# The skip term of a state-space stage: a diagonal matmul in the place of a VectorE operation

**Profile.** How to read it: one execution, slowest core, us unless ns; L and a number is a source line. 1 busy time by engine, 2 the same in 40 slices (tenths; PEclk the granted TensorE clock), 3 DMA queues, 4 the chain that set the end, 5 groups by cost and what they waited for, 6 DMA issues and landing times. The chain is left out here.

```text
span 4278.3 us, 56849 instructions
## 1 busy us (share of the span) xinstructions
PE 3176.0 (74%) x13088; PEld 2088.0 (49%) x13088; DVE 3209.0 (75%) x6899; ACT 2256.1 (53%) x4306; POOL 2557.9 (60%) x2867
## 2 busy tenths in 40 slices
PE   3268888888888888863480499998999899821594
PEld 2133434434434334423360178777777788721473
DVE  5549989999999999988463177877877878864364
ACT  2245545555555555531370277877877777700573
POOL 3335555555555555546551587887887877537463
PEclk6578889998998999885695599999999999955897
DMA  4533333333333333323353100000000000021465
GB/s 150 176 103 96 96 96 95 106 103 97 109 102 95 96 106 96 92 95 100 122 173 106 34 1 12 5 9 13 5 9 7 10 8 3 6 63 48 162 205 201
DMA packets 219485, 343.38 MB, mean 80 GB/s; under 512 B 31165, under 2 KB 163191, under 8 KB 212760
## 3 DMA queue, kind: packets, MB, share of 16 engines
q1 hardware_dynamic: 149612, 238.52, 19.0%
q10 hardware_dynamic: 51628, 82.65, 5.3%
q0 software_dynamic: 17920, 18.79, 1.5%
HBM read 218.15 MB, written 125.45 MB: 80 GB/s over the span
## 5 line engine op out<-in xcount | busy, mean ns | idle before, releaser
L787 POOL TENSOR_TENSOR mb_dbu<-mb_du,mb_bb 128x375 f32<-128x375 f32 x1024 | 935.3, 916 | 730.0 <-DVE mb_hs L868 627.6
L636 PE MATMUL mb_py<-mb_hc,mb_ident 128*128 128x375 f32 x2048 | 946.4, 567 | 223.5 <-DVE mb_hc L860 117.3
L749 ACT ACTIVATE mb_da<-mb_dt,mb_a_neg 128x375 f32<-128x375 f32 x1024 | 585.6, 575 | 648.1 <-DVE mb_hs L868 619.7
L636 PEld LDWEIGHTS mb_py<-mb_hc,mb_ident 128*128 128x128 f32 x2048 | 376.0, 210 | 535.3 <-DVE mb_hc L860 336.2
L2055 POOL TENSOR_TENSOR at_pr<-at_pr,at_gs 125x750 f32<-125x750 f32 x384 | 552.3, 1438 | 30.2
L860 DVE TENSOR_TENSOR mb_hc<-mb_hs,mb_cb 128x375 f32<-128x375 f32 x1024 | 533.7, 522 | 45.2 <-PE mb_cb L625 44.6
L868 DVE TENSOR_TENSOR_SCAN mb_hs<-mb_da,mb_hs,mb_dbu 128x375 f32<-128x375 f32 x512 | 507.0, 990 | 45.8 <-ACT mb_da L749 45.4
L868 DVE TENSOR_TENSOR_SCAN mb_hs<-mb_da,mb_dbu 128x375 f32<-128x375 f32 x512 | 474.4, 929 | 18.4 <-issue 11.6
L1974 DVE TENSOR_REDUCE at_mx<-at_sc 125x1 f32<-125x750 f32 x384 | 357.5, 931 | 156.4 <-PE at_sc L1760 155.7
L1966 DVE TENSOR_TENSOR at_plo<-at_pt,at_phi 125x375 fp32r<-125x375 f32 x768 | 384.0, 541 | 72.0 <-ACT at_phi L1861 65.0
L1772 PE MATMUL at_pt<-at_ident,at_pr 125*125 125x125 f32 x2304 | 355.7, 289 | 29.7 <-DVE at_plo L1966 15.7
(11 more groups left out here) (238 smaller groups left out, 5962.7 us busy)
## 6 DMA issues: line engine op xcount, KB each, us to landing
mb_bb<-brow SPq DMA_DIRECT2D x128, 750.0 KB, 5.1
f_w<-wsp SPq DMA_DIRECT2D x50, 1024.0 KB, 5.1
xs<-mb_zero ACTq DMA_DIRECT2D x32, 1560.0 KB
wsp<-tok_whl SPq DMA_DIRECT2D x32, 512.0 KB, 4.0
f_xr<-xs SPq DMA_DIRECT2D x50, 260.0 KB, 2.7
n_h<-h SPq DMA_DIRECT2D x24, 375.0 KB
h<-n_h ACTq DMA_DIRECT2D x24, 375.0 KB
tok_wraw<-in_f_W SPq DMA_DIRECT2D x32, 256.0 KB, 4.8
```

What stands on the lines that cost most here:

```text
L636: nc.tensor.matmul(py[:, c, 0:H], ident[:], hc[:, j % 4], start=(n == 0), stop=(n == D_STATE - 1)).then_inc(summed, 1)
L749: nc.scalar.activation(da[:, j % 2, 0:H], dt[:, d, c, k * H:(k + 1) * H], ACT.Exp, scale=a_neg[:, d, c, n:n + 1]).then_inc(da_ready, 1)
L787: nc.gpsimd.tensor_tensor(dbu[:, j % 4], du[:, d, c, k * H:(k + 1) * H], bb[:, g % 4, n % BN], ALU.mult).then_inc(dbu_ready, 1)
```

**Old kernel.**

- time, median of 3 runs (lowest, highest): 4289.07 us (4278.94, 4289.23)
- the profiled execution: its time, its span: 4280.21 us, 4278.3 us
- mean granted TensorE clock, share of full speed: 0.854
- busy over the span: TensorE, VectorE, ScalarE, GpSimd: 74%, 75%, 53%, 60%
- one turn, 993.6 to 1093.0 us: VectorE, TensorE busy: 94.3, 85.2 of 99.4 us
- of it, 1002 to 1040 us: TensorE busy: 38.0 of 38.0 us
- VectorE waiting for `cb` of TensorE, 400 to 2000 us: 41.6 us in 93 waits

**Reference program.**

```python
def step(h, inp):
    dt_t, B_t, C_t, u_t = inp
    dA = jnp.exp(dt_t[..., None] * A)
    h = dA * h + dt_t[..., None] * B_t[:, None, :] * u_t[..., None]
    return (h, jnp.einsum('bdn,bn->bd', h, C_t))
...
y = ys.swapaxes(0, 1) + xc * D_skip
y = y * jax.nn.silu(z)
return jnp.einsum('ble,de->bld', y, W_out)
```

**Patch.** Two diagonal matrices per direction are made once (`skip`, the identity times D). Each sum over states begins with a matmul of `skip` and `u`, with `start=True`, and `finish_y` loses one of its two passes. TensorE waits for `yv_ready`, the end of the remaining pass, where it waited for `y_read`. To make room in SBUF, `pick_f` (used at set-up only) is laid into `hs`.

```diff
+        skip = m.sb("skip", [128, 2, NG, 128])
...
             def turn(q, d, first, more):
...
-                    if n == 0 and not (first and k == 0):
-                        pe.wait_ge(y_read, 4 * q + 2 * k - 1 + c)
+                    if n == 0:
+                        if not (first and k == 0):
+                            pe.wait_ge(yv_ready, 4 * q + 2 * k - 1 + c)
+                        nc.tensor.matmul(py[:, c, 0:H], skip[:, d, c], u[:, d, c, k * H:(k + 1) * H], start=True, stop=False)
                     pe.wait_ge(hc_ready, UNITS * q + j + 1)
-                    nc.tensor.matmul(py[:, c, 0:H], ident[:], hc[:, j % 4], start=(n == 0),
+                    nc.tensor.matmul(py[:, c, 0:H], ident[:], hc[:, j % 4], start=False,
                                      stop=(n == D_STATE - 1)).then_inc(summed, 1)
...
+            dve.wait_ge(ident_made, 2)
+            for d in range(2):
+                for c in range(NG):
+                    nc.vector.tensor_scalar(skip[:, d, c], ident[:], vec[:, d, 2, c:c + 1], None, ALU.mult).then_inc(skips, 1)
...
                 for c in range(NG):
                     dve.wait_ge(summed, UNITS * s + (k + 1) * UNITS // 2 - 1 + c)
-                    nc.vector.scalar_tensor_tensor(yv[:, k, c], u[:, d, c, k * H:(k + 1) * H], vec[:, d, 2, c:c + 1],
-                                                   py[:, c, 0:H], ALU.mult, ALU.add).then_inc(y_read, 1)
-                for c in range(NG):
-                    dve.wait_ge(y_read, 4 * s + 2 * k + c + 1)
-                    nc.vector.tensor_tensor(yv[:, k, c], yv[:, k, c], sz[:, d, c, k * H:(k + 1) * H],
+                    nc.vector.tensor_tensor(yv[:, k, c], py[:, c, 0:H], sz[:, d, c, k * H:(k + 1) * H],
                                             ALU.mult).then_inc(yv_ready, 1)
```

More of the change, by code:

```diff
@@ L414, in stage_mamba @@
         ident = m.sb("ident", [128, 128])
-        pick_f, pick = m.sb("pick_f", [64, D_STATE, 128]), m.sb("pick", [64, D_STATE, 128], F32R)
+        skip = m.sb("skip", [128, 2, NG, 128])
+        pick = m.sb("pick", [64, D_STATE, 128], F32R)
         PAD = D_CONV - 1
@@ L426, in stage_mamba @@
         hs = m.sb("hs", [128, D_STATE, NG, H])
+        pick_f = hs[0:64].rearrange("p n c l -> p (n c l)")[:, 0:D_STATE * 128].rearrange("p (n m) -> p n m", n=D_STATE)
         hc = m.sb("hc", [128, 4, H])
@@ L444, in stage_mamba @@
         da_ready, dbu_ready, scanned, cb_ready = m.sem("da_ready"), m.sem("dbu_ready"), m.sem("scanned"), m.sem("cb_ready")
-        hc_ready, summed, y_read, yv_ready = m.sem("hc_ready"), m.sem("summed"), m.sem("y_read"), m.sem("yv_ready")
+        hc_ready, summed, skips, yv_ready = m.sem("hc_ready"), m.sem("summed"), m.sem("skips"), m.sem("yv_ready")
         stored = [m.sem(f"stored{k}") for k in range(2)]
@@ L537, in _ @@
             pe.wait_ge(pads, 1)
+            pe.wait_ge(skips, 2 * NG)
             def free(n):
@@ L766, in _ @@
             nc.gpsimd.memset(zero[:].rearrange("p (r c) -> p r c", c=ROW)[:, :, D:D + 1], float(SKIP)).then_inc(zero_made, 1)
-            nc.gpsimd.memset(pick_f[:], 0.0).then_inc(pick_made, 1)
+            nc.gpsimd.memset(pick_f, 0.0).then_inc(pick_made, 1)
             pool.wait_ge(pick_made, 1)
             for r, base in enumerate((-D_STATE, -D_STATE - 32)):
-                nc.gpsimd.affine_select(out=pick_f[:], in_=pick_f[:], compare_op=ALU.not_equal, fill=1.0,
+                nc.gpsimd.affine_select(out=pick_f, in_=pick_f, compare_op=ALU.not_equal, fill=1.0,
                                         base=base, pattern=[[-1, D_STATE], [0, 128]],
@@ L798, in _ @@
                     nc.vector.tensor_tensor(w_tap[:, d, k], w_in[:, d, 0:D_INNER], w_tap[:, d, k], ALU.mult).then_inc(taps, 1)
+            dve.wait_ge(ident_made, 2)
+            for d in range(2):
+                for c in range(NG):
+                    nc.vector.tensor_scalar(skip[:, d, c], ident[:], vec[:, d, 2, c:c + 1], None, ALU.mult).then_inc(skips, 1)
             dve.wait_ge(pick_made, 3)
-            nc.vector.tensor_copy(pick[:], pick_f[:]).then_inc(picks, 1)
+            nc.vector.tensor_copy(pick[:], pick_f).then_inc(picks, 1)
+            dve.wait_ge(picks, 1)
             dve.wait_ge(a_step, 1)
```

**Estimate beforehand.** TensorE was taken to bound the first half, with VectorE waiting for ScalarE at unit 37; 1.3 plus 1.0 us makes 2.3 us a turn, over 15 turns some 34 us: 4289 + 34 = 4323, predicted 4322 us, range 4296 to 4342.

**After the run.** Change in run time: +1.2%.

The changed kernel takes 4335.59 us (median; 4331.50 to 4336.08), the kernel before, measured beside it, 4284.13 us (4278.94 to 4289.23): a ratio of 1.0118, 95% interval 1.0100 to 1.0136, some 51 us slower. The profiled execution took 4336.08 us with a span of 4334.2 us (before: 4280.21 and 4278.3 us).

What follows compares the result with a forecast made beforehand.

Steps and rivals of the forecast that it cites:

- The direction and the time: Whole kernel: slower by over 0.3%, chance 0.79, at 4322 us, range 4296 to 4342.
- The VectorE passes lie off the path: Two passes per half leave VectorE (1.11 us before unit 3); the time returns as waits for TensorE or, at unit 37, ScalarE.
- The strongest case for the other side: TensorE has unseen slack; VectorE's 1.1 us gain in each of 32 halves shows, 35 us, giving 4254 us; faster: chance 0.07.
- First half: TensorE is the limit, so two matmuls at full clock push it by 1.3 us: From finish_y to the first half's end TensorE never idles; two added matmuls of 0.64 us lengthen the chain by 1.3 us.
- Second half: an estimated 1.0 us: Behind the 3.68 us gap TensorE starts slowly; two more matmuls before the row of C and the projections cost 1.0 us.

**Why the prediction was right, and what it missed.**

The main cause: the two added matmuls stand at the head of each sum, right behind the place where TensorE has idled for 2.1 to 4.9 us waiting for VectorE, and ahead of the next row of C, for which VectorE waits. TensorE mostly runs at 1.2 GHz there (granted clock 0.54 to 0.56 in the turn looked at), so that a matmul takes 1.25 us instead of 0.63. It did so before the change too; but now the row of C comes behind four slow matmuls instead of two. VectorE's waits for C rose from 44.6 to 112.4 us. With matmuls without a use put into those gaps, so that the clock stayed up, the changed kernel took 4250.9 us instead of 4335.6; with the same two matmuls moved to the end of each sum it took 4277.8 us, and the kernel before took 4279.0 to 4284.1 us beside these runs.

VectorE's work on the finished sums, `finish_y`, cuts each turn in two: the first half runs up to it at unit 37, with the input projection of the next sequence in it, the second half from there to unit 3 of the next turn. "Plain" is the commonest length of either before the change, 48.38 and 51.40 us.

- **The direction and the time held.** Slower was forecast, 4322 us with a range from 4296 to 4342 (the sum as written, 4289 + 34, gives 4323); 4335.6 us was measured. The loss, 34 us in the forecast, was 51.5.
- **"The VectorE passes lie off the path": nearly right.** With the matmuls left out, and with them u*D, the kernel took 0.9980 (0.9968 to 0.9992) of the time before, 11 us for 64 passes. Ahead of unit 37 the pass turned into wait, 1.82 to 2.86 us for ScalarE. The strongest case for the other side, a gain of 35 us, did not come.
- **"First half: TensorE is the limit, so two matmuls at full clock push it by 1.3 us": right.** The plain first half grew by 1.23 us, and by 1.26 more when the matmul was issued twice. The two matmuls run slowly themselves, but the slow stretch behind the wait was not longer with them (granted clock 0.55 over 6.5 us before, 0.56 after, in the first half looked at), so the half loses no more than their time at full clock. With the gaps filled it took 48.17 us, the two matmuls included. TensorE was still busy for all of the 43 us behind the wait; without the slow start, which the kernel before has as well, it saved more than the matmuls cost.
- **"Second half: an estimated 1.0 us": the mis-sized term.** The second halves grew by 40.0 us in all, 2.5 us each. 2.1 us show in plain turns where the clock is full later on: there the row of C behind the four slow matmuls is late, and VectorE's waits for C in the first 17 us of all second halves rose from 1.2 to 23.5 us. It is 5.7 us where the clock falls again, 18 us further on, in front of the next sequence's step-size projections. Granted clocks of 0.62 to 0.72 in that stretch came in 9 of 14 turns, in 4 before. The prediction had no term for this. VectorE's waits for C from 17 us on were 11.5 us before the change, 30.2 after it, and 1.5 with the gaps filled, where no such stretch was left.
- In these traces the starts of two matmuls stand 1.24 to 1.42 us apart behind most gaps and 0.63 to 0.73 without one. The Trainium skill, page "TensorE: Matmul & The Clock Gate", section "Part 1: The HAM clock gate", says that the throttled state is the default and that activity releases it. The traces agree in the main, but not at every gap: behind 2 of the 31 in the changed kernel TensorE ran at full clock from its first matmul on.

What stays open: which turns get a low stretch. It changed from kernel to kernel (9, 7, 5, 4 or none of 14) with edits that moved work by a microsecond or two, and behind gaps of the same length, 3.5 us, TensorE started mostly at 1.25 us a matmul and sometimes at 0.63. Each experiment changes this along with what it was meant to change, so differences of 10 us between them are not assigned to anything finer.

**What to carry to other kernels.**

Work moved to an engine is priced by the place in the queue where it lands. In this kernel TensorE's time was dearest directly behind a long wait: the waiting consumer was next in line, and the granted clock was low. Look at the granted clock in the window right behind the wait, and put added matmuls late in the sum, where the engine idled anyway. In a stretch that TensorE never leaves idle, look at how it enters it: added matmuls cost their time there (1.26 us a half), but an entry at half clock had cost more than that.

**What was not expected of the hardware.**

Twelve matmuls that nobody needs at each wait, and six more in one later gap, made a kernel 85 us faster (4335.59 to 4250.93 us; 77 us by the ratios to the kernel before), because TensorE stayed at 2.4 GHz behind those waits (granted clock 1.00 instead of 0.54 to 0.56 in the turns looked at). The filled kernel before gained only 7 us by its ratio (0.9982 of 4278.95). And a doubled matmul at the head of the sum did not lengthen the second halves (884.6 to 878.3 us in all): in three of them the clock behind the gap was up, and six matmuls and the way to the row of C took 3.98 us; in 12 the six took 5.67 us, where four had mostly taken 5.30.
